# The first norm and the first experts in one block, with the late weights' transfers held by a wait

## The chip, the cores and the metric

The kernel runs as one program on the eight cores of one Trainium2 chip. Each core works on its own share of the tokens and never talks to another. The metric is the device time of the slowest core, in microseconds (us).

## The reference

Four layers run one after another on a tensor of 2 x 1024 tokens with 256 features: a mixture of experts, a causal softmax attention, a ternary feed-forward layer with its own mixture, and a linear attention. Only the first matters here. Its input is normalised, and a router picks two of eight experts for each token:

```
xn = (x - mean(x)) / sqrt(var(x) + 1e-5)
s  = xn @ gate_w.T                      # 8 scores for each token
w  = sqrt(softplus(s))
top two of (w + gate_b) -> combine weights cw[t, e] = w or 0
h_e = silu(xn @ w1_e.T) * (xn @ w3_e.T) * cw[:, e]     # 176 hidden features for each expert
y  = sum over e of h_e @ w2_e.T, plus one shared expert without a router
```

The kernel joins the eight routed experts and the shared one into a single hidden axis of 13 pieces of 128 (`JC` is 13).

## The kernel before

A core holds 1024 tokens as 8 tiles of 128, and works on them in two chunks (`NCH`) of 512 tokens, four tiles (`TPC`) each. Every engine has its own instruction list. They meet through semaphores, and at the end of each block all engines wait for each other.

**First norm** (`first_norm`, a block of its own). SyncE (SP in the profile) and ScalarE (ACT) issue the input's transfers. SP goes on to the constants `neghalf` and `identf`, and then to `w1`, `w3` (semaphore `experts_loaded`), `sel` and `w2` (`down_loaded`). ACT goes on to `gate_w` and the router's constants, of which `gate_b` is the last (`gate_loaded`). VectorE (DVE) takes the statistics of chunk 0 (L159, L197 to L205), then `split_gate` (L309 to L313), which cuts the router's weights into three bf16 parts, then the statistics of chunk 1. GpSimd (POOL) raises the variance to the power -0.5 with `neghalf` as the exponent (L239). DVE normalises (L219), TensorE (PE) turns the tiles (L250), ACT copies the high halves out as fp16 (L261), and DVE subtracts to get the low halves (L229). DVE's last instruction in the block waits for `gate_loaded` (L231).

**First experts** (`experts`, the next block). SP issues the `late` transfers at its start: `w_gate_up` (2 MB), fifteen smaller ones of the softmax layer (1.2 MB together), `w_proj`, and the last layer's weights. PE computes the router's scores (L330), then runs steps s = 0 to 32. In a step it computes gate and up for one piece (L691), and from step 5 (`LEAD`) on combine (L701), from step 7 on down (L713). ACT squares `w3` in two halves of 1.59 us each (L752; the first stands ahead of the exponential), then applies the router's functions (L337, L342, L347), then silu (L766). DVE carries the router's long chain of small operations (L362 to L417) with the products (L785) between them. `hs.power` (L604 to L612) gives the scale of the hidden values, on which `hidden` (L802) and ACT's scaling of `w2` (L775) wait. In step s, ACT's list holds silu of s, then the high half of the hidden values of s - 6 (L748), then the scaling of piece s - 5 of `w2`, and then what `beside` puts at that step.

**Beside.** `Beside` is a table of (engine, step) with extra work of later layers. At ACT step 5 stands the first cast of `w_gate_up` (`cast(0)`, L893 to L896), which waits for that transfer. PE takes its sums at step 6 (L903), and at step 7 the first fold of the rotation into `wq` (L1212), which waits for all transfers of `late_loaded`.

Of the kernel before, what the change touches and what calls it, by code (L numbers as in the profile page):

```python
# [8 lines left out]
P = 128  # L9
# [5 lines left out]
D = 256  # L15
KD = D // P
TT = TOK // P

CH = 512
# [143 lines left out]
def first_norm(k, X, PS, identf, neghalf, XH, XL, loads, route):  # L163

    nc = k.nc
    with ExitStack() as ctx:
        stats = k.stats[:, 0:TT, :]
        w = [k.sb(ctx, f"ln_w{i}", [P, TT], F32) for i in range(7)]
        mean, dif, m2, d2, v1, var, rstd = w
        XN = k.sb(ctx, "ln_xn", [P, 2, TPC, D], F32)  # L170
        stat_done = k.sem("stat_done")
        var_ready = k.sem("var_ready")
        rstd_ready = k.sem("rstd_ready")
        xn_ready = k.sem("xn_ready")
        xt_ready = k.sem("xt_ready")
        hi_ready = k.sem("hi_ready")
        evacuated = k.sem("evacuated")
        with nc.Block() as block:

            @block.sync  # L180
            def _(sp):
                k.load_sync(sp)
                for dst, src, loaded in loads:
                    sp.dma_start(dst, src).then_inc(loaded, 16)

            @block.vector
            def _(dve):
                def tokens(n):
                    dve.wait_ge(k.x_loaded[n], 32)
                    for t in range(TPC * n, TPC * (n + 1)):  # L190
                        token_stats(dve, stats, X, t, stat_done)

                def variance(n):
                    mean, dif, m2, d2, v1, var, _ = (t[:, TPC * n:TPC * (n + 1)] for t in w)
                    st, before = stats[:, TPC * n:TPC * (n + 1), :], (TPC + 6) * n + TPC
                    dve.wait_ge(stat_done, before)
                    dve.tensor_tensor(mean, st[:, :, 1], st[:, :, 4], ALU.add).then_inc(stat_done, 1)  # L197
                    dve.tensor_tensor(dif, st[:, :, 1], st[:, :, 4], ALU.subtract).then_inc(stat_done, 1)
                    dve.tensor_tensor(m2, st[:, :, 2], st[:, :, 5], ALU.add).then_inc(stat_done, 1)
                    dve.wait_ge(stat_done, before + 3)  # L200
                    dve.tensor_scalar(mean, mean, 0.5, None, ALU.mult).then_inc(stat_done, 1)
                    dve.tensor_tensor(d2, dif, dif, ALU.mult).then_inc(stat_done, 1)
                    dve.tensor_scalar(v1, m2, 1.0 / D, LN_EPS, ALU.mult, ALU.add).then_inc(stat_done, 1)
                    dve.wait_ge(stat_done, before + 6)
                    dve.scalar_tensor_tensor(out=var, in0=d2, scalar=0.25, in1=v1, op0=ALU.mult, op1=ALU.add).then_inc(var_ready, 1)  # L205

                tokens(0)
                variance(0)
                route.split_gate(dve)
                tokens(1)  # L210
                variance(1)

                def normalize(n):
                    dve.wait_ge(rstd_ready, n + 1)
                    if n >= 2:
                        dve.wait_ge(xt_ready, KD * (n - 1))
                    for j in range(TPC):
                        t = TPC * n + j
                        dve.tensor_scalar(XN[:, n % 2, j, :], X[:, t, :], mean[:, t:t + 1], rstd[:, t:t + 1],  # L219
                                          ALU.subtract, ALU.mult).then_inc(xn_ready, 1)  # L220

                normalize(0)
                for n in range(NCH):
                    if n + 1 < NCH:
                        normalize(n + 1)
                    chunk = slice(n * CH, (n + 1) * CH)
                    for d in range(KD):
                        dve.wait_ge(hi_ready, KD * n + d + 1)
                        dve.tensor_tensor(XL[:, d, chunk], PS[:, KD * (n % 2) + d, 0:CH], XH[:, d, chunk],  # L229
                                          ALU.subtract).then_inc(evacuated, 1)  # L230
                dve.wait_ge(k.gate_loaded, 16 * k.n_gate)  # L231

            @block.gpsimd
            def _(pool):
                pool.wait_ge(k.norm_loaded, 16 * k.n_norm)
                for n in range(NCH):
                    half = slice(TPC * n, TPC * (n + 1))
                    pool.wait_ge(var_ready, n + 1)
                    pool.tensor_tensor(rstd[:, half], var[:, half], neghalf[:, 0:TPC], ALU.pow).then_inc(rstd_ready, 1)  # L239

            @block.tensor
            def _(pe):
                pe.wait_ge(k.norm_loaded, 16 * k.n_norm)
                for n in range(NCH):
                    pe.wait_ge(xn_ready, TPC * (n + 1))
                    if n >= 2:
                        pe.wait_ge(evacuated, KD * (n - 1))
                    for d in range(KD):
                        for j in range(TPC):
                            mm = pe.transpose(PS[:, KD * (n % 2) + d, j * P:(j + 1) * P],  # L250
                                              XN[:, n % 2, j, d * P:(d + 1) * P], identf[:, :])
                        mm.then_inc(xt_ready, 1)

            @block.scalar
            def _(act):
                k.load_scalar(act)
                for n in range(NCH):
                    chunk = slice(n * CH, (n + 1) * CH)
                    for d in range(KD):
                        act.wait_ge(xt_ready, KD * n + d + 1)  # L260
                        act.activation(XH[:, d, chunk], PS[:, KD * (n % 2) + d, 0:CH],  # L261
                                       ACT.Copy).then_inc(hi_ready, 1)


class Route:
# [59 lines left out]
    def scores(self, pe, XH, XL, n=None):  # L325
        sel, _, _ = self.part(n)
        for t in range(sel.start, sel.stop):
            for s, src in enumerate((XH, XL)):
                for d in range(KD):
                    mm = pe.matmul(self.G2[:, t * PARTS * E:(t + 1) * PARTS * E], src[:, d, t * P:(t + 1) * P],  # L330
                                   self.gate[:, d, :, :], start=(s == 0 and d == 0), stop=(s == 1 and d == 1))
        mm.then_inc(self.scores_ready, 1)
# [282 lines left out]
def experts(k, X, PS, XH, XL, W, C, stat_done, beside, route, CWT, squared=None, late=()):  # L615
# [11 lines left out]
    with ExitStack() as ctx:  # L627
# [36 lines left out]
        with nc.Block() as block:  # L664

            if late:
                @block.sync
                def _(sp):
                    for dst, src, loaded in late:
                        sp.dma_start(dst, src).then_inc(loaded, 16)  # L670

            @block.gpsimd
            def _(pool):
                if squared is not None:
                    hs.root(pool, C["neghalf"])
                for s in range(STEPS + LEAD):
                    beside.run("pool", s, pool)

            @block.tensor
            def _(pe):  # L680
# [37 lines left out]
                if squared is not None:  # L718
                    pe.wait_ge(route.gate_ready, 1)
                route.scores(pe, XH, XL)  # L720
# [22 lines left out]
            def _(act):  # L743
# [10 lines left out]
                if squared is not None:  # L754
                    act.wait_ge(k.experts_loaded, 32)
                    square(0)
                for s in range(STEPS + LEAD):
# [11 lines left out]
                    if LEAD <= s < LEAD + JC and squared is not None:  # L769
                        c = s - LEAD  # L770
                        w2 = W["w2"][:, c, :]
                        if c == 0:
                            act.wait_ge(k.down_loaded, 32)
                            act.wait_ge(hs.ready, 1)
                        act.activation(w2, w2, ACT.Copy, scale=hs.inverse[:, c:c + 1]).then_inc(w2_ready, 1)  # L775
# [4 lines left out]
            def _(dve):  # L780
# [35 lines left out]

                if squared is not None:
                    route.chain(dve, dve.tensor_tensor(g2[:, :, :], W["gate_w"][:, :, :], W["gate_w"][:, :, :], ALU.mult))
                    dve.tensor_reduce(gs[:, :], g2[:, :, :].rearrange("p d e -> p (d e)"), X_AX, ALU.add).then_inc(gate_norm_ready, 1)
# [7 lines left out]
                square(0)  # L827
                route.choose(dve, "bi", "oh1")
# [2155 lines left out]
def moe_layer(k, X, PS, C, W, XH, XL, norm, beside, loads, late):  # L2984

    with ExitStack() as ctx:
# [4 lines left out]
        first_norm(k, X, PS, C["identf"], C["neghalf"], XH, XL, loads, route)  # L2991
        experts(k, X, PS, XH, XL, W, C, norm.stat_done, beside, route, CWT, (W2, squares_ready), late)
# [255 lines left out]
```

## Time and profile before

| | us |
|---|---|
| median of 3 runs | 577.46 (575.28 to 577.89) |
| the profiled execution's own time | 578.17 |
| its span, on the slowest core (core 6) | 576.4 |
| spans of the eight cores | 570.2 to 576.4 |
| PE busy | 509.2 |
| DVE busy | 428.3 |
| ACT busy | 356.8 |
| POOL busy | 185.7 |

A row of the timeline gives the start, the duration, the engine, the line, what is written from what, and in brackets the idle time before it with what ended it. Transfers are issued by SP or ACT (SPq, ACTq), and the time to landing runs from the issue to the semaphore. The granted clock of PE is 1.00 at 2.4 GHz and 0.50 at 1.2 GHz.

### The profile page before, as it was taken

How to read it: one execution, taken by the hardware profiler on the slowest of the kernel's cores; microseconds unless marked ns; L12 is line 12 of the kernel's file. 1: busy time of each engine (PE TensorE's matmuls, PEld its weight loads, DVE VectorE, ACT ScalarE, POOL GpSimd, SP SyncE). 2: the span in 40 equal slices, each digit the busy share in tenths (PEclk: the TensorE clock that was granted, in tenths of full speed). 3: DMA queues.
4: the chain of work that ended last, by engine and by line, in shares of the span. 5: the costliest groups of instructions: out<-in, count | busy, mean ns of one | idle time of the engine just before them, and what ended most of it. 6: DMA issues, size and time to landing. Idle time of an engine off the chain costs nothing. (4 is left out here: it accounts for less than half of the span.)

```text
span 576.4 us, 10280 instructions; the slowest of 8 cores (570.2 to 576.4 us)
## 1 busy us (share of the span) xinstructions
PE 509.2 (88%) x3814; PEld 250.1 (43%) x3814; DVE 428.3 (74%) x921; ACT 356.8 (62%) x528; POOL 185.7 (32%) x224
## 2 busy tenths in 40 slices
PE   0789999878899899999999998999987997999965
PEld 0435655441312223323323354654564554846544
DVE  4677888666898799999997637879876675664244
ACT  0657774431647587887887885673454866766724
POOL 1010102210037676776564520016602544200004
PEclk9999999995759799999999999999999999999979
DMA  7690000023310000000000000000004300000000
GB/s 215 204 289 5 1 1 1 1 52 90 94 48 1 1 1 2 1 1 2 2 2 3 1 1 1 1 1 1 1 1 103 135 1 0 1 1 2 3 0 18
DMA packets 16288, 18.63 MB, mean 32 GB/s; under 512 B 7992, under 2 KB 13784, under 8 KB 15984
## 3 DMA queue, kind: packets, MB, share of 16 engines
q1 hardware_dynamic: 14688, 17.26, 10.0%
q10 hardware_dynamic: 1552, 0.73, 0.5%
q8 instruction: 30, 0.49, 0.4%
q14 instruction: 18, 0.15, 0.1%
HBM read 16.34 MB, written 1.57 MB: 31 GB/s over the span
## 5 line engine op out<-in xcount | busy, mean ns | idle before, releaser
L1749 DVE TENSOR_REDUCE maxima<-banks 128x1 f32<-128x512 f32 x256 | 159.2, 680 | 17.5 <-PE banks L1585 16.5
L1721 ACT ACTIVATE pt<-banks 128x1024 f32<-128x1024 f32 x128 | 129.0, 1025 | 40.9 <-PE banks L1607 37.0
L1585 PE MATMUL banks<-k_stack,q_stack 48*128 48x512 f16 x256 | 89.8, 428 | 3.9 <-DVE maxima L1749 3.0
L1622 PE MATMUL banks<-pt,v_aug 128*32 128x256 f32 x1024 | 82.1, 402 | 0.0
L1607 PE MATMUL banks<-q_stack,k_stack 58*128 58x512 f16 x256 | 71.6, 403 | 0.0
L1585 PEld LDWEIGHTS banks<-k_stack,q_stack 48*128 48x128 f16 x256 | 21.0, 95 | 72.0 <-DVE maxima L1749 48.8
L1798 POOL TENSOR_TENSOR pt<-pt,own 128x512 f32<-128x512 f32 x32 | 40.7, 1279 | 23.6 <-ACT pt L1721 23.6
L691 PE MATMUL banks<-x_high,w 128*128 128x512 f16 x104 | 40.4, 389 | 1.0 <-DVE moe_s L785 0.8
L2064 PE MATMUL banks<-x_high,w 128*128 128x512 f16 x104 | 39.5, 379 | 1.2 <-DVE w_gate_up L2156 1.2
L691 PE MATMUL banks<-x_low,w 128*128 128x512 f16 x104 | 40.3, 387 | 0.0
L2064 PE MATMUL banks<-x_low,w 128*128 128x512 f16 x104 | 39.4, 379 | 0.0
L1622 PEld LDWEIGHTS banks<-pt,v_aug 128*32 128x32 f32 x1024 | 21.7, 110 | 40.6 <-issue 29.6
L995 PE MATMUL banks<-x_high,wq_ternary 128*128 128x512 f16 (+1 forms) x88 | 30.6, 357 | 2.6 <-DVE ff_h L1107 1.6
L1068 POOL TENSOR_TENSOR ff_ss<-ff_ss,ff_sq 128x512 f32<-128x512 f32 (+1 forms) x21 | 24.6, 1171 | 24.2 <-ACT ff_sq L1040 24.1
L995 PE MATMUL banks<-x_low,wq_ternary 128*128 128x512 f16 (+1 forms) x88 | 30.5, 357 | 0.0
L2124 ACT ACTIVATE w_gate_up<-banks 128x512 f32<-128x512 f32 x26 | 15.5, 595 | 24.0 <-PE banks L2064 23.8
L2084 PE MATMUL banks<-w,q_scale 128*128 128x256 bf16 x208 | 27.1, 273 | 3.7 <-DVE q_scale L2160 2.2
L1107 DVE SCALAR_TENSOR_TENSOR ff_h<-banks,ffn_scale,ff_s 128x512 f32<-128x512 f32 (+1 forms) x22 | 14.4, 653 | 20.1 <-PE banks L995 13.4
L713 PE MATMUL banks<-w,moe_h_halves 128*128 128x256 bf16 x208 | 27.1, 273 | 1.9 <-DVE moe_h_halves L793 1.5
L785 DVE TENSOR_TENSOR moe_s<-banks,moe_s 128x512 f32<-128x512 f32 x26 | 17.9, 687 | 12.0 <-ACT moe_s L766 11.4
L2156 DVE TENSOR_TENSOR w_gate_up<-banks,w_gate_up 128x512 f32<-128x512 f32 x26 | 17.9, 687 | 11.3 <-ACT w_gate_up L2124 7.8
L1018 PE MATMUL banks<-wq_ternary,ff_h_halves 128*128 128x256 bf16 x160 | 21.6, 273 | 4.4 <-DVE ff_h_halves L1077 2.8
(402 smaller groups left out, 1004.0 us busy)
## 6 DMA issues: line engine op xcount, KB each, us to landing
w<-in_w SPq DMA_DIRECT2D x3, 832.0 KB, 13.5
w_gate_up<-in_w_gate_up SPq DMA_DIRECT2D x1, 2048.0 KB, 10.3
v_aug<-in_zeros SPq DMA_DIRECT2D x4, 512.0 KB, 6.3
q_stack<-qk_parts SPq DMA_DIRECT2D x18, 64.0 KB, 2.2
w_proj<-in_w_proj SPq DMA_DIRECT2D x1, 1024.0 KB, 9.6
q_stack<-in_zeros SPq DMA_DIRECT2D x2, 512.0 KB, 7.6
k_stack<-qk_parts SPq DMA_DIRECT2D x12, 48.0 KB, 2.0
x<-in_x ACTq DMA_DIRECT2D x2, 256.0 KB, 6.1
```

The lines of the kernel that those rows point to most:

```text
L691: mm = pe.matmul(PS[:, bank, :], w[:, d, cols], src[:, d, n * CH:(n + 1) * CH], start=(d == 0 and q == 0), stop=(d == 1 and q == 1))
L713: mm = pe.matmul(Y[:, j, :], HP[:, b, part, j * P:(j + 1) * P], W["w2"][:, c, :], start=(c == 0 and part == 0 and j % 2 == 0), stop=(c == ...
L995: mm = pe.matmul(PS[:, bank, 0:CH], GU[:, d, cols_at(off + c * P, P)], src[:, d, n * CH:(n + 1) * CH], start=(d == 0 and q == 0), stop=(d ...
L1068: pool.tensor_tensor(SS[:, n % 2, :], SS[:, n % 2, :], SQ[:, b, :], ALU.add).then_inc(ss_ready, 1)
L1585: pe.matmul(PS[:, bank["max", a], :], QS[rows, pair, half * CH + i * P:half * CH + (i + 1) * P], KS[rows, pair // 2, kh * CH:(kh + 1) * CH ...
L1607: pe.matmul(PS[:, 2 * j + e, :], KS[rows, unit, s * P:(s + 1) * P], QS[rows, 2 * unit + j, half * CH:(half + 1) * CH], start=True, stop=Tr ...
L1622: mm = pe.matmul(PO[32 * g:32 * g + 32, cols], VA[:, ev % NKV, key_tile(r), :], PT[:, r % PT_BUF, g, cols], start=(st == 0 and piece == 0) ...
L1721: act.activation(PT[:, r % PT_BUF, 2 * j:2 * j + 2, :], PS[:, 2 * j:2 * j + 2, :], ACT.Exp).then_inc(exp_done, 1)
L1749: dve.tensor_reduce(M[:, p, e * TPC + i:e * TPC + i + 1, kh], PS[:, bank["max", a], :], X_AX, ALU.max).then_inc(max_done, 1)
L1798: pool.tensor_tensor(tile, tile, L["own"][:, :].unsqueeze(1).broadcast_to([P, GRP, P]), ALU.mult).then_inc(own_masked, 1)
L2064: mm = pe.matmul(PS[:, bank, :], w[:, d, cols], src[:, d, n * CH:(n + 1) * CH], start=(d == 0 and q == 0), stop=(d == 1 and q == 1))
L2084: mm = pe.matmul(Y[:, j, :], HP[:, b, part, j * P:(j + 1) * P], W["w2"][:, c, :], start=(c == 0 and part == 0 and j % 2 == 0), stop=(c == ...
```

## The change

`first_norm` opens no block any more. It returns its five engine programs, and `experts` runs them at the head of its own block. With that:

- DVE takes both chunks' statistics first. `split_gate` moves behind the normalisation of chunk 1, ahead of the subtractions of chunk 0.
- DVE's wait for `gate_loaded` moves from the norm's end to just ahead of the router's first choice.
- POOL's exponent comes from a memset of its own (128 x 4), and its wait for `neghalf` and `identf` moves behind both powers.
- PE waits for the low halves of a chunk ahead of that chunk's scores, in place of a block's end ahead of all.
- SP waits for `experts_loaded` and `gate_loaded`, and then issues the late transfers.
- ACT scales piece c of `w2` in step c + 6 in place of c + 5.

```
-def first_norm(k, X, PS, identf, neghalf, XH, XL, loads, route):
-        with nc.Block() as block:
+def first_norm(k, ctx, X, PS, identf, XH, XL, loads, route):
+    exponent = k.sb(ctx, "ln_exponent", [P, TPC], F32)
...
                 tokens(0)
                 variance(0)
-                route.split_gate(dve)
                 tokens(1)
                 variance(1)
...
         normalize(0)
         for n in range(NCH):
             if n + 1 < NCH:
                 normalize(n + 1)
+                route.split_gate(dve)
             chunk = slice(n * CH, (n + 1) * CH)
             for d in range(KD):
                 dve.wait_ge(hi_ready, KD * n + d + 1)
                 dve.tensor_tensor(XL[:, d, chunk], ..., ALU.subtract).then_inc(evacuated, 1)
-        dve.wait_ge(k.gate_loaded, 16 * k.n_gate)

     def gpsimd(pool):
-        pool.wait_ge(k.norm_loaded, 16 * k.n_norm)
+        pool.memset(exponent[:, :], -0.5).then_inc(exponent_set, 1)
+        pool.wait_ge(exponent_set, 1)
         for n in range(NCH):
             pool.wait_ge(var_ready, n + 1)
             pool.tensor_tensor(rstd[:, half], var[:, half], exponent[:, :], ALU.pow).then_inc(rstd_ready, 1)
+        pool.wait_ge(k.norm_loaded, 16 * k.n_norm)
...
+    return Engines(tensor, scalar, vector, gpsimd, sync, evacuated)

     def scores(self, pe, XH, XL, n=None, ready=None):
         for t in range(sel.start, sel.stop):
+            if ready is not None and t % TPC == 0:
+                pe.wait_ge(ready, KD * (t // TPC + 1))

 def experts(...):                      # one block for both
             @block.sync
             def _(sp):
+                head.sync(sp)
+                sp.wait_ge(k.experts_loaded, 32)
+                sp.wait_ge(k.gate_loaded, 16 * k.n_gate)
                 for dst, src, loaded in late:
                     sp.dma_start(dst, src).then_inc(loaded, 16)
# PE, ACT, DVE and POOL: head.tensor(pe), head.scalar(act), head.vector(dve), head.gpsimd(pool) first
# ACT, step s
-                    if LEAD <= s < LEAD + JC and squared is not None:
-                        c = s - LEAD
+                    if LEAD < s <= LEAD + JC and squared is not None:
+                        c = s - LEAD - 1
# DVE
                 square(0)
+                dve.wait_ge(k.gate_loaded, 16 * k.n_gate)
                 route.choose(dve, "bi", "oh1")
```

## Rows read from the trace of the kernel before

**Rows 1.** The page: span of the profiled core, and of all cores.
```profile
span 576.4 us, 10280 instructions; the slowest of 8 cores (570.2 to 576.4 us)
```

**Rows 2.** Timeline, core 6, first norm: statistics, power, gate parts, normalisation.
```profile
8.59 0.16 DVE L205 SCALAR_TENSOR_TENSOR ln_w<-ln_w,ln_w 128x4 f32<-128x4 f32 x1
9.55 0.18 DVE L309 CAST gate_parts<-gate_w 128x16 bf16<-128x16 f32 x1 [0.80 <-DMA gate_w<-in_gate_w]
...
9.78 1.03 POOL L239 TENSOR_TENSOR ln_w<-ln_w,neghalf 128x4 f32<-128x4 f32 x1 [9.35 <-DMA identf<-in_identf]
...
10.47 1.40 DVE L159 BATCH_NORM_STATS2 token_stats<-x 128x6 f32<-128x256 f32 x4
...
12.68 2.83 DVE L219 TENSOR_SCALAR ln_xn<-x,ln_w,ln_w 128x256 f32<-128x256 f32 x8
```

**Rows 3.** Timeline, core 6: low halves, the next block's start, the router's start.
```profile
15.95 0.69 DVE L229 TENSOR_TENSOR x_low<-banks,x_high 128x512 f16<-128x512 f32 x1 [0.44 <-ACT x_high L261]
...
18.51 0.69 DVE L229 TENSOR_TENSOR x_low<-banks,x_high 128x512 f16<-128x512 f32 x1 [0.16 <-ACT x_high L261]
...
21.02 0.17 DVE L818 TENSOR_TENSOR gate_squares<-gate_w 128x16 f32<-128x16 f32 x1 [1.82 <-PEq L178]
...
22.07 0.36 DVE L362 TENSOR_REDUCE rt_sc<-banks 128x64 f32<-128x192 f32 x1 [0.66 <-PE banks L330]
```

**Rows 4.** Timeline of issues, core 6; then DMA issues (w3 first): size, us to landing.
```profile
2.90 0.91 SPq L184 DMA_DIRECT2D w<-in_w  x2
...
5.30 1.08 ACTq L139 DMA_DIRECT2D gate_b<-in_gate_b  x1
...
w<-in_w SPq DMA_DIRECT2D x1, 832.0 KB, 13.5
...
gate_b<-in_gate_b ACTq DMA_DIRECT2D x1, 32.0 KB, 15.2
...
w_gate_up<-in_w_gate_up SPq DMA_DIRECT2D x1, 2048.0 KB, 10.3
```

**Rows 5.** ACT's exponential (timeline); DVE's waits, 22.0 to 39.6 us: total, times, longest.
```profile
22.94 0.26 ACT L337 ACTIVATE rt_ex<-rt_nab 128x64 f32<-128x64 f32 x1 [0.36 <-DVE rt_sp L365]
...
DVE moe_s L785 <- ACT moe_s L766: 0.4, 1, 0.4
DVE moe_s L785 <- PE banks L691: 0.3, 1, 0.3
```

**Rows 6.** Timeline, core 6, steps 5 to 7: ACT, then PE.
```profile
39.65 0.51 ACT L775 ACTIVATE w<-w,moe_inverse 128x256 bf16<-128x256 bf16 x1 [2.92 <-DVE moe_inverse L612]
40.07 0.61 ACT L893 ACTIVATE wq_ternary<-w_gate_up 128x512 bf16<-128x512 f32 x1
...
41.77 0.58 ACT L766 ACTIVATE moe_s<-banks 128x512 f32<-128x512 f32 x1
...
40.40 0.39 PE L701 MATMUL banks<-cwt,sel 128*128 128x512 bf16 x1 [0.68 <-DVE moe_h L802]
41.40 0.39 PE L903 MATMUL banks<-w_gate_up,group 128*128 128x512 bf16 x1 [0.61 <-ACT w_gate_up L895]
...
43.72 1.05 PE L713 MATMUL banks<-w,moe_h_halves 128*128 128x256 bf16 x8 [0.21 <-DVE moe_h_halves L793]
```

**Rows 7.** Timeline: last low half and the router's start, core 1, then core 7.
```profile
17.39 0.69 DVE L229 TENSOR_TENSOR x_low<-banks,x_high 128x512 f16<-128x512 f32 x1 [0.16 <-ACT x_high L261]
21.40 0.36 DVE L362 TENSOR_REDUCE rt_sc<-banks 128x64 f32<-128x192 f32 x1 [0.66 <-PE banks L330]
...
17.75 0.69 DVE L229 TENSOR_TENSOR x_low<-banks,x_high 128x512 f16<-128x512 f32 x1 [0.16 <-ACT x_high L261]
20.24 0.36 DVE L362 TENSOR_REDUCE rt_sc<-banks 128x64 f32<-128x192 f32 x1 [0.66 <-PE banks L330]
```

**Rows 8.** Windows: busy PE, PEld, DVE, ACT, POOL, granted clock, DMA; core 6, then 0.
```profile
192.00:199.00 7.00, 5.90 (x37) 1.49 (x37) 3.71 (x7) 2.89 (x3) 4.60 (x7) 0.55 0.00 1
...
192.00:199.00 7.00, 6.93 (x72) 2.33 (x72) 6.42 (x13) 5.01 (x5) 4.85 (x4) 1.00 0.01 3
```

More of the change, by code:

```diff
@@ L160, in token_stats @@
                         X[:, cols_at(t, 1), :].rearrange("p t d -> p (t d)")).then_inc(done, 1)
[L163 to L208, printed above, removed]
-                route.split_gate(dve)
[L210 to L262, printed above, removed]
@@ L323, in fields @@
         return {name: t[:, sel, :] for name, t in self.T.items()}
-    def scores(self, pe, XH, XL, n=None):
+    def scores(self, pe, XH, XL, n=None, ready=None):
         sel, _, _ = self.part(n)
         for t in range(sel.start, sel.stop):
+            if ready is not None and t % TPC == 0:
+                pe.wait_ge(ready, KD * (t // TPC + 1))
             for s, src in enumerate((XH, XL)):
@@ L612, in power, with experts @@
         dve.reciprocal(self.inverse[:, :], self.scale[:, :]).then_inc(self.ready, 1)
-def experts(k, X, PS, XH, XL, W, C, stat_done, beside, route, CWT, squared=None, late=()):
+def experts(k, X, PS, XH, XL, W, C, stat_done, beside, route, CWT, head, squared, late):
     nc = k.nc
@@ L664, in experts, with _ @@
         with nc.Block() as block:
[L666 to L670, printed above, removed]
+            @block.sync
+            def _(sp):
+                head.sync(sp)
+                sp.wait_ge(k.experts_loaded, 32)
+                sp.wait_ge(k.gate_loaded, 16 * k.n_gate)
+                for dst, src, loaded in late:
+                    sp.dma_start(dst, src).then_inc(loaded, 16)
             @block.gpsimd
             def _(pool):
+                head.gpsimd(pool)
                 if squared is not None:
@@ L716, in down @@
                     mm.then_inc(halves_used, 1)
-                if squared is not None:
-                    pe.wait_ge(route.gate_ready, 1)
-                route.scores(pe, XH, XL)
+                head.tensor(pe)
+                pe.wait_ge(route.gate_ready, 1)
+                route.scores(pe, XH, XL, ready=head.added)
                 if squared is not None:
@@ L752, in square @@
                     act.activation(W2[:, 1, d, :], W["w3"][:, d, :], ACT.Square).then_inc(squares_ready, 1)
-                if squared is not None:
-                    act.wait_ge(k.experts_loaded, 32)
-                    square(0)
+                head.scalar(act)
+                act.wait_ge(k.experts_loaded, 32)
+                square(0)
                 for s in range(STEPS + LEAD):
@@ L768, in _ @@
                         high(s - LEAD - 1)
-                    if LEAD <= s < LEAD + JC and squared is not None:
-                        c = s - LEAD
+                    if LEAD < s <= LEAD + JC and squared is not None:
+                        c = s - LEAD - 1
                         w2 = W["w2"][:, c, :]
@@ L815, in stats @@
                         token_stats(dve, k.stats, X, n * TPC + j, stat_done)
+                head.vector(dve)
                 if squared is not None:
@@ L827, in _ @@
                 square(0)
+                dve.wait_ge(k.gate_loaded, 16 * k.n_gate)
                 route.choose(dve, "bi", "oh1")
@@ L2990, in moe_layer @@
         squares_ready = k.sem("weight_squares_ready")
-        first_norm(k, X, PS, C["identf"], C["neghalf"], XH, XL, loads, route)
-        experts(k, X, PS, XH, XL, W, C, norm.stat_done, beside, route, CWT, (W2, squares_ready), late)
+        head = first_norm(k, ctx, X, PS, C["identf"], XH, XL, loads, route)
+        experts(k, X, PS, XH, XL, W, C, norm.stat_done, beside, route, CWT, head, (W2, squares_ready), late)
 def place_hidden_scale(k, beside, fs, squares, WQ, C, bank, proj, route, squared):
```

84 lines of the change are left out of this document (added).

## The prediction

> **What bounds the kernel now.** I read the page first, then the timeline of the first 45 us engine by engine, the waits, and the DMA issues. The profiled execution's span is 576.4 us on core 6, and the eight cores span 570.2 to 576.4 [rows 1]; its own time is 578.17, so 1.8 us lie around the span, and it stands 0.7 above the median of 577.46. After the first 45 us PE hardly waits in this layer, and no core depends on another, so what is saved at the start moves all that follows. The whole change lies in that start, so its own chain matters and not the busy shares.
>
> That chain is DVE's at first: statistics, powers, normalisation, low halves. DVE goes from the last variance operation of chunk 0 at 8.59 through the gate parts, which wait 0.80 us for `gate_w`, to the statistics of chunk 1 at 10.47, and normalises from 12.68 [rows 2]. The last low half starts at 18.51 and ends at 19.20. Then nothing until 21.02: DVE sits 1.82 us at the block's end, and the router's first reduction starts at 22.07 [rows 3]. What ended last there is the router's last constant: `gate_b` was issued at 5.30 and took 15.2 us, so it landed at 20.5 [rows 4]. It isn't needed until the router's first choice, some 4.6 us after the reduction.
>
> From 22 to 39.6 the chain is again DVE's. After the reduction it waits only 0.4 us for ACT and 0.3 us for PE in rows of the waits view [rows 5]. So PE's speed there changes little; the start of the reduction sets the rest.
>
> **The change part by part.**
>
> *Statistics without the gate parts between.* In an unbroken row DVE starts the next operation 0.08 us after the start of the variance operation: chunk 1's statistics start at 8.67 and not at 10.47, 1.80 us earlier. The normalisation starts at 12.68 - 1.80 = 10.88. It needs the power of chunk 0: ready to start at 8.8 and 1.03 long, done by 9.9, if it no longer waits for the constants, which held it to 9.78 [rows 2]. The second power keeps its place behind its variance. The memset on POOL stands at the very start, beside the input's transfer, and costs nothing; without that cover it would cost POOL a few tenths.
>
> *The gate parts behind the normalisation.* Five operations, of which the first starts at 9.55 and the row of them ends where the statistics start at 10.47: 0.92 to 1.0 us [rows 2]. DVE is free at about 13.7 and done with them at 14.7. The first low half would have started at 15.95 - 1.80 = 14.15, so it is 0.55 late. But the low halves come every 0.85 us (15.95 to 18.51 is three of them) and last 0.69, of which 0.16 is idle [rows 3], and adjacent ones overlap to a step of about 0.60. Three steps give back up to 0.75. The last one starts at 18.51 - 1.80 = 16.71 and ends at 17.40. Cost 0; if the slack were not there, 0.55.
>
> *The block's end goes.* PE scores chunk 0 while DVE takes chunk 1's low halves. Behind the last low half stand 16 of the 32 score matmuls. From the block's opening to the reduction is 1.05 us for 32 [rows 3]; for 16 I take 0.70, between 0.5 and 1.05. The reduction then starts at 17.40 + 0.70 = 18.10, against 22.07: **3.97 us** earlier on core 6. The two small operations for the gate's norm fit into those 0.70.
>
> *What is late next.* First `w3`: the second of the two issued in the 0.91 us from 2.90, at about 3.4, with 13.5 us to landing: 16.9 [rows 4]. ACT now has its square of `w3` ahead of the exponential. ACT's last high half ends at 16.7, the square runs 1.59 us from 16.9 to 18.5, and the exponential is wanted at 22.94 - 3.97 = 18.97 [rows 5]. That is a margin of 0.45 us, and PE's first expert matmul at 18.5 has a larger one. Second `gate_b`: the choice comes at about 22.7, behind its 20.5. So both new waits on DVE's and ACT's side are covered. Bounds for this part: 0 if it fits, 0.5 lost if `w3` lands a microsecond late.
>
> *The held transfers.* Behind SP's wait stand only the late transfers. The block's end held them to 21.0 before; the wait for `gate_loaded` holds them to 20.5. So this part moves them by 0.4 us and no more. `w_gate_up` takes 10.3 us [rows 4] and lands at 30.9; ACT's first cast now wants it at about 32.7. The fifteen behind it are 1.2 MB; at the same pace, 3.2 MB in 10.3 x 3.2/2.0 = 16.5 us, they are there at 37.1, and PE's first fold wants them at about 40. Both fit, by 1.8 and some 3 us. Cost 0.
>
> The Trainium skill speaks against holding them: its page "DMA: Bandwidth & Descriptors" (Rules for kernel authors) says to issue a transfer early and to wait for it late, so that its fixed cost lies beside computing. By that rule the idle DMA between the router's constants and the late weights would be a loss; in the rows it is one only when a landing passes the moment of its use, which I weigh as a rival below.
>
> *ACT's scaling one step later.* In step 5 ACT now goes from silu straight to the first cast and no longer waits 2.92 us for the hidden scale; the cast's three parts, which ran from 40.07 to 41.77 ahead of the next silu, move into that gap [rows 6]. Times in the frame of before: cast 36.7 to 38.5, silu of step 6 at 38.9 in place of 41.77. PE still waits for the first hidden value at 40.40 (0.68 us), but not the 0.61 us for the cast's sizes at 41.40, and its next gate matmul moves from 41.62 to 40.84. The first down stood at 43.72 behind a wait of 0.21, plus some 0.2 of drain [rows 6]: the high half is now made at 40.4, the low half ends at 41.7, and the down follows the up matmuls at once at 42.57. That is **1.15 us**. Bounds: 0, if another wait takes its place, and 1.5, all three waits (0.68 + 0.61 + 0.21). I take 1.15, since from there on PE has work without a gap. The scaling of piece c still stands a step ahead of the down that reads it.
>
> **The sum.** Core 6: 3.97 + 1.15 = 5.1 us, span 571.3, its execution 573.1. The other cores differ in the first term: it is the reduction's start less the last low half's, plus 0.41 (core 6: 22.07 - 18.51 + 0.41). Core 1 gives 21.40 - 17.39 + 0.41 = 4.42, core 7 gives 20.24 - 17.75 + 0.41 = 2.90 [rows 7], and the mean over the eight cores is 3.7. Which core is slowest differs from execution to execution, so for the median I take the mean: 577.46 - 3.7 - 1.15 = **572.6 us**, 0.8% faster. Its own range is 571.0 to 574.4.
>
> **Rivals.** A change below 0.5% (2.9 us, so a time from 574.6 to 580.3) can't be told from none.
>
> *A. The reordering on ACT gives nothing.* For it: the product chain on DVE is nearly full there. Against: DVE stands behind the late silu. Then 577.46 - 3.7 = 573.8. Chance 0.12.
>
> *B. A late landing bounds.* For it: less than half a microsecond of margin at `w3`, and the fold wants its fifteen transfers 5 us earlier. If these land 3 us later than I estimate, or `w3` 1 us, 0.5 to 1 us are lost: 573.4. Against: nothing waits for them now. Chance 0.07.
>
> *C. The granted clock decides over the slowest core.* Core 6 has a stretch of 7 us, 192 to 199, at 0.55, in which PE is busy 5.90 us; core 0 has 1.00 there [rows 8]. Such a stretch costs some 3 us, and where it falls isn't the same on any two cores. One more of them on the slowest core: 572.6 + 3 = 575.6, no change to be told. Chance 0.11. One fewer: 569.6. Chance 0.06.
>
> *D. Slower: the first cast, now ahead of silu, waits for `w_gate_up`.* ACT's list is in order, so silu of step 6, its product, and PE's step 8 stand behind that cast. Place: ACT step 5. Price: each microsecond that `w_gate_up` lands past 32.7 costs one. It takes the whole gain from 32.7 + 5.1 = 37.8 on, 17 us after its issue, and a landing at 41.5 gives 577.46 + 3.7 = 581.2. For it: 2 MB are wanted 4 to 5 us earlier and issued only 0.4 us earlier. Against: 10.3 us measured. Chance 0.03.
>
> *E. The change doesn't do what it says.* If the merged block still waits for the constants' landing at 20.5 somewhere ahead of the scores, only the 0.5 us behind it and the ACT term are left: 577.46 - 1.65 = 575.8. Against: the only waits for them are SP's and DVE's at the choice. Chance 0.03.
>
> **Numbers.** The forecast has 0.58, A 0.12, B 0.07, C 0.11 and 0.06, D 0.03, E 0.03. Low: the case with one slow stretch fewer, 569.6; high: up to C's 575.6 and E's 575.8. Faster by over 0.5%: the forecast, A, B and the good half of C, less a tail of each past 574.6: 0.80. Within 0.5%: 0.15. Slower: 0.05.
>
> **What would show it.** Right: chunk 1's statistics follow chunk 0's variance without a gap; normalisation near 10.9; the reduction near 18.1 on core 6 and the exponential 0.9 behind it; `w_gate_up` issued near 20.5; the cast ahead of silu of step 6; PE's wait for the cast gone; the first fold near 40. Wrong: an idle time on ACT ahead of the square or the cast with a transfer as its end, a wait of PE for the low halves above 0.9 us between the two score groups, or cores whose start is 5 us earlier and whose spans are not.

## The result, and the profile after

| | before | changed |
|---|---|---|
| median, us | 577.67 (4 runs) | 571.54 (4 runs) |
| ratio, with its 95% interval | | 0.989 (0.985 to 0.993) |
| the same in two later comparisons | | 0.992 (0.988 to 0.996), 0.991 (0.989 to 0.994) |
| spans of the eight cores, profiled execution | 570.2 to 576.4 | 565.4 to 569.2 |
| mean of the eight spans | 572.6 | 567.4 |

The kernel is 0.8 to 1.1% faster; 572.6 us was forecast, 0.8%. One of the four runs of the changed kernel was at 626 us, with one die at a low clock; it stands in the median (571.33 without it) and is left out of the ratio, and such runs occur with the kernel before as well.

First the timeline of the changed kernel on core 6, the core whose rows stand ahead of the prediction. Line numbers are those of the changed kernel: L202 was L205, L215 was L219, L226 was L229, L361 was L362, L768 was L766, L897 was L893, L1216 was L1212. In the variants further down, lines can stand a few numbers off.

```profile
8.17 0.16 DVE L202 SCALAR_TENSOR_TENSOR ln_w<-ln_w,ln_w 128x4 f32<-128x4 f32 x1
8.84 1.41 DVE L159 BATCH_NORM_STATS2 token_stats<-x 128x6 f32<-128x256 f32 x4 [0.51 <-DMA x<-in_x]
11.06 2.83 DVE L215 TENSOR_SCALAR ln_xn<-x,ln_w,ln_w 128x256 f32<-128x256 f32 x8
13.81 0.17 DVE L306 CAST gate_parts<-gate_w 128x16 bf16<-128x16 f32 x1
14.72 2.01 DVE L226 TENSOR_TENSOR x_low<-banks,x_high 128x512 f16<-128x512 f32 x3
16.90 0.69 DVE L226 TENSOR_TENSOR x_low<-banks,x_high 128x512 f16<-128x512 f32 x1 [0.16 <-ACT x_high L256]
18.29 0.36 DVE L361 TENSOR_REDUCE rt_sc<-banks 128x64 f32<-128x192 f32 x1 [0.41 <-PE banks L329]
...
8.49 1.01 POOL L235 TENSOR_TENSOR ln_w<-ln_w,ln_exponent 128x4 f32<-128x4 f32 x1 [7.66 <-DVE ln_w L202]
...
17.64 0.23 PE L329 MATMUL banks<-gate_parts,x_high 128*128 128x24 bf16 x2 [0.91 <-DVE x_low L226]
...
19.17 0.26 ACT L336 ACTIVATE rt_ex<-rt_nab 128x64 f32<-128x64 f32 x1 [0.83 <-DVE rt_sp L364]
...
20.31 0.34 SPq L671 DMA_DIRECT2D w_gate_up<-in_w_gate_up  x1
...
32.90 0.62 ACT L897 ACTIVATE wq_ternary<-w_gate_up 128x512 bf16<-128x512 f32 x1
35.16 0.60 ACT L768 ACTIVATE moe_s<-banks 128x512 f32<-128x512 f32 x1 [0.45 <-PE banks L693]
37.18 0.49 ACT L777 ACTIVATE w<-w,moe_inverse 128x256 bf16<-128x256 bf16 x1
...
36.67 0.39 PE L703 MATMUL banks<-cwt,sel 128*128 128x512 bf16 x1 [0.68 <-DVE moe_h L804]
36.90 0.38 PE L907 MATMUL banks<-w_gate_up,group 128*128 128x512 bf16 x1
38.84 1.04 PE L715 MATMUL banks<-w,moe_h_halves 128*128 128x256 bf16 x8
39.93 1.03 PE L1216 MATMUL banks<-rope_q,wq 128*128 128x256 f32 x4
```

The statistics of chunk 1 follow chunk 0's variance, but with a wait of 0.51 us for the second half of the input that [rows 2] could not show, since there it had landed while DVE waited for `gate_w`. The power starts at 8.49 and waits for DVE alone. The last low half of [rows 3] at 18.51 is at 16.90, and the reduction follows it by 1.39 us and not by 3.56. Of [rows 6], the cast has moved ahead of silu, silu comes 0.5 us behind it, ACT no longer waits for the hidden scale, and PE goes from combine to the cast's sums without the wait of 0.61. The first fold, 45.07 before, starts at 39.93: 5.14 us earlier. Of these, 0.42 are no part of the change: this core's input was there at 6.03 and not at 6.45.

One row crosses a sign of being wrong. PE waits 0.91 us between its two groups of scores, and the prediction put the sign at above 0.9 us. On every core the reduction still follows the last low half by 1.35 to 1.39 us, where 1.39 was forecast, so the sign was set too near: the last low half ends at 17.59 and PE's second group starts at 17.64, and no time is lost between them.

The span of core 6 fell by 9.4 us, not by 5.1. The windows view of the changed kernel for the stretch of [rows 8] (busy PE, PEld, DVE, ACT, POOL, then granted clock) shows where most of the rest lies:

```profile
192.00:199.00 7.00, 6.68 (x73) 1.99 (x69) 6.84 (x14) 5.44 (x7) 4.07 (x6) 1.00 0.00 0
```

The stretch at 0.55 isn't there in this execution. Core 6's mean granted clock was 0.951 over 576.4 us and is 0.958 over 567.0, which makes 28.2 and 23.8 us short of full speed; this estimate of 4.4 us is about what 9.4 has above 5.1. So a single core's span is a poor measure of a change of this size, and the slowest of eight a worse one. I therefore took seven marks from each core's timeline and used their means over the eight cores. They cut the start into terms, each free of the clock of later stages. Every row is one profiled execution. In us:

| kernel | first statistics to normalisation | to last low half | to reduction | to product 0 | to hidden scale's inverse | to first fold | first fold at | mean span |
|---|---|---|---|---|---|---|---|---|
| before | 6.78 | 5.80 | 3.28 | 6.49 | 10.89 | 5.76 | 44.48 | 572.6 |
| changed | 5.02 | 5.84 | 1.37 | 6.49 | 10.81 | 4.38 | 39.50 | 567.4 |
| the same again (a1) | 5.04 | 5.80 | 1.37 | 6.49 | 10.82 | 4.38 | 39.35 | 569.4 |
| the same again (a2) | 4.95 | 5.80 | 1.35 | 6.49 | 10.81 | 4.51 | 39.55 | 567.3 |
| e1 scaling in step c + 5 | 4.98 | 5.82 | 1.36 | 6.49 | 10.90 | 5.81 | 40.97 | 568.9 |
| e2 gate parts between | 6.99 | 5.71 | 1.35 | 6.49 | 10.81 | 4.34 | 41.26 | 568.6 |
| e3 no hold | 4.96 | 5.78 | 1.37 | 10.65 | 12.61 | 4.34 | 45.34 | 571.5 |
| e4 two blocks | 4.88 | 5.81 | 2.18 | 6.50 | 10.96 | 4.34 | 40.37 | 568.6 |
| e5 before, scaling later | 6.52 | 5.76 | 3.12 | 6.49 | 10.82 | 4.34 | 42.53 | 570.1 |
| e6 w_gate_up last | 5.04 | 5.80 | 1.36 | 6.50 | 10.82 | 10.44 | 45.39 | 573.4 |
| e7 squares on POOL | 4.96 | 5.77 | 2.65 | 8.71 | 10.92 | 4.34 | 43.08 | 571.7 |
| e8 hold for w1, w3 only | 4.96 | 5.84 | 1.37 | 7.16 | 11.00 | 4.34 | 40.24 | 567.2 |
| e9 power waits for constants | 5.46 | 5.79 | 1.36 | 6.50 | 10.76 | 4.35 | 39.86 | 567.5 |
| e10 square ahead of product | 5.06 | 5.75 | 1.36 | 7.08 | 11.76 | 4.34 | 40.92 | 568.2 |

Three terms change and the others stand within 0.1: 1.76, 1.91 and 1.38 us. The fold comes 4.98 us earlier and the mean span is 5.2 shorter.

A mean span from one execution can mislead: a1's, of the same kernel, is 2 us longer than the others. The eight spans are known for every execution, so here are their means over all executions that the ratios use. Each group was measured beside its own kernel before; the standard error of a mean of the eight spans is 0.1 to 0.3 us.

| group | kernel | executions | mean of the eight spans | mean of the slowest core |
|---|---|---|---|---|
| 1 | before | 22 | 572.6 | 575.0 |
| 1 | changed (a1) | 9 | 567.6 | 570.7 |
| 1 | e1 | 9 | 569.4 | 573.0 |
| 1 | e2 | 10 | 569.1 | 572.2 |
| 1 | e4 | 9 | 568.4 | 570.7 |
| 2 | before | 25 | 572.1 | 574.1 |
| 2 | e3 | 10 | 572.3 | 574.8 |
| 2 | e5 | 10 | 570.6 | 572.6 |
| 2 | e6 | 7 | 573.2 | 575.0 |
| 2 | e7 | 10 | 571.3 | 574.1 |
| 3 | before | 15 | 572.3 | 574.4 |
| 3 | changed (a2) | 8 | 567.1 | 569.7 |
| 3 | e8 | 9 | 567.4 | 572.4 |
| 3 | e9 | 4 | 567.6 | 569.5 |
| 3 | e10 | 4 | 568.1 | 570.2 |

The changed kernel is 5.0 and 5.2 us shorter in this measure, so the start's gain arrives at the end.

### The profile page after: what moved, and what is told of

It is laid out like the page before. It is cut to its first block and busy times, and to the rows that moved or that the text cites. A ratio compares the mean times of both kernels' runs of the same rounds, so it can differ in the third digit from the quotient of the medians.

```text
span 569.2 us, 10253 instructions; the slowest of 8 cores (565.4 to 569.2 us)
## 1 busy us (share of the span) xinstructions
PE 503.5 (88%) x3796; PEld 249.5 (44%) x3814; DVE 428.0 (75%) x921; ACT 356.8 (63%) x528; POOL 185.8 (33%) x225
## 5 line engine op out<-in xcount | busy, mean ns | idle before, releaser
L1626 PE MATMUL banks<-pt,v_aug 128*32 128x256 f32 x1024 | 80.8, 396 | 0.1
L2128 ACT ACTIVATE w_gate_up<-banks 128x512 f32<-128x512 f32 x26 | 15.5, 596 | 24.0 <-PE banks L2068 23.8
## 6 DMA issues: line engine op xcount, KB each, us to landing
w<-in_w SPq DMA_DIRECT2D x3, 832.0 KB, 12.4
```

The lines of the kernel that those rows point to most:

```text
L1626: mm = pe.matmul(PO[32 * g:32 * g + 32, cols], VA[:, ev % NKV, key_tile(r), :], PT[:, r % PT_BUF, g, cols], start=(st == 0 and piece == 0) ...
```

## The experiments

My theory: four independent terms, the statistics' order, the block's end with the constants' wait in it, ACT's order, and a hold that changes nothing against before. Its rivals: the gains overlap; the input bounds; the hold costs; something else bounds that chain.

**The changed kernel again (a1, a2).** The measure for the two comparisons.

> The changed kernel once more, beside its variants. Both theories: mean of the eight spans 567 to 568 us, the median some 5.5 us under the kernel before; the router's first reduction 1.37 us behind the start of the last low half on every core, first fold 4.3 to 4.4 us behind the inverse scale.

> The changed kernel once more, as the measure for the three beside it: the router's first reduction about 12.2 us behind the first statistics, product 0 6.45 us behind the reduction, the inverse scale 10.8 us behind product 0, the first fold 4.34 behind that.

Medians 572.77 and 571.83 against 577.48 and 576.61 of the kernel before. The marks' means repeat within 0.1 us, but for the fold term of a2 (4.51 against 4.38). The mean span of a1's profiled execution is 2 us longer: cores 4 and 5 took 575 us at a mean clock of 0.93 and the other six 567 to 568. And in a2, core 2 shows what rival B had in mind, in PE's waits (total, times, longest):

```profile
PE banks L1216 <- DMA k_high<-in_k_rows: 1.1, 1, 1.1
```

There the last of the fifteen small late transfers landed just ahead of 40.42, where the fold starts, and the core's fold term is 5.63 where 4.34 is usual. It happened on single cores only (core 3 of the first execution and core 2 of a1 lost 0.3), and is the 0.13 by which a2's mean fold term is above the other two. The prediction's other sign shows too: on three of the 24 cores of these three executions ACT waited 0.2 to 1.0 us for `w3` ahead of its square. From the reduction to product 0 these cores still took 6.49 to 6.50 us, so it cost nothing.

**e1: ACT's scaling back.**

```
-                    if LEAD < s <= LEAD + JC and squared is not None:
-                        c = s - LEAD - 1
+                    if LEAD <= s < LEAD + JC and squared is not None:
+                        c = s - LEAD
```

> The changed kernel with ACT's scaling of w2 back in step c + 5. Theory (the later scaling frees ACT for the cast and the next silu, and PE for its step): from the inverse scale to the first fold 5.8 us again in place of 4.34, and the spans 1.4 us longer, nothing else moved. Rival (the 1.4 us came from the earlier start, for example from weights or casts that are there sooner): 4.3 us as in the changed kernel and equal spans.

The fold term is 5.81 again, and of the other terms none moves by over 0.1; over all executions the mean of the spans is 1.7 us longer than a1's, the median 2.2. The theory holds. ACT's timeline on core 1, and behind the dots PE's, show the old order's waits back:

```profile
36.01 0.51 ACT L777 ACTIVATE w<-w,moe_inverse 128x256 bf16<-128x256 bf16 x1 [2.92 <-DVE moe_inverse L611]
36.43 0.61 ACT L897 ACTIVATE wq_ternary<-w_gate_up 128x512 bf16<-128x512 f32 x1
...
38.13 0.58 ACT L768 ACTIVATE moe_s<-banks 128x512 f32<-128x512 f32 x1
...
37.76 0.39 PE L907 MATMUL banks<-w_gate_up,group 128*128 128x512 bf16 x1 [0.61 <-ACT w_gate_up L899]
...
40.97 0.38 PE L703 MATMUL banks<-cwt,sel 128*128 128x512 bf16 x1
41.43 1.10 PE L1216 MATMUL banks<-rope_q,wq 128*128 128x256 f32 x4
```

The fold starts 0.46 us behind combine here and 0.22 behind it in the changed kernel (39.71 and 39.93 on core 6). The fold also waits for the scales that DVE writes in step 6 (`scale_ready`), and in the old order these end later than combine: in the kernel before DVE's row is

```profile
44.24 0.68 DVE L909 TENSOR_SCALAR q_scale<-banks 128x512 bf16<-128x512 f32 x1
```

and ends at 44.92, 0.15 ahead of the fold at 45.07; in e1 it ends 0.15 ahead too. In the changed kernel it ends at 39.26, long before combine. That is the quarter microsecond that the forecast's 1.15 lacked: up to the first down, measured from the inverse scale, the gain is 1.16.

**e5: the same edit on the kernel before, alone.**

> The kernel before with ACT's scaling one step later and nothing else. Theory (the terms are independent): from the inverse scale to the first fold 4.34 us in place of 5.76, spans 1.4 us shorter. Rival (the cast, moved ahead of the silu, waits for w_gate_up in this kernel, where it is issued no earlier): under 1 us.

Fold term 4.34 against 5.76; median 574.71 against 576.50, ratio 0.997 (0.995 to 0.999), and the mean of the spans 1.5 us shorter. So ACT's term is the same with and without the merged block.

**e2: the gate parts between the statistics.**

```
         variance(0)
+        route.split_gate(dve)
         tokens(1)
...
                 normalize(n + 1)
-                route.split_gate(dve)
```

> The changed kernel with the five gate-part operations back between the two chunks' statistics. Theory (1.65 us of the gain is this order): normalisation starts 1.7 us later against the first statistics, and the first reduction too, since the last low half loses nothing to the gate parts behind the normalisation; spans 1.5 to 1.8 us longer. Rival (the second half of the input bounds anyway, as its waits of 0.2 to 1.3 us on five cores suggest): normalisation under 1 us later, spans under 1 us longer.

The first term is 6.99, some 2.0 us longer, and the next 0.1 shorter: the gate parts behind the normalisation cost 0.1 us at most. The rival's cap didn't show, because with the gate parts first the wait for `gate_w` comes back, and at 0.9 to 2.6 us it is longer than the wait for the input. The fold is 1.7 to 1.9 later and the mean of the spans 1.5; the median, 573.50 against a1's 572.77, can't tell it.

**e4: two blocks, without the constants' wait at the end of the first.** The head's five programs stand in a block of their own, and the block of the experts follows.

> The changed kernel with the norm in a block of its own again, but no engine waits for the router's constants at its end. It tells the block's end by itself from the wait for the constants. Theory: both cost; the reduction comes 0.5 (end of block) plus 1.05 (all 32 score matmuls behind it) behind the end of the last low half, 2.2 us behind its start: 0.9 us more than in the changed kernel, and 1.0 less than the 3.28 of the kernel before, which the constants cost. Rival (the end of a block is free when all engines are done, only the constants held it): 1.4 to 1.7 us and spans equal to the changed kernel's.

2.18 us from the last low half to the reduction, against 1.37 and 3.28: the block's end costs 0.8 and the constants' wait 1.1. On core 1 (DVE's timeline):

```profile
17.67 0.69 DVE L226 TENSOR_TENSOR x_low<-banks,x_high 128x512 f16<-128x512 f32 x1 [0.16 <-ACT x_high L256]
18.68 0.18 DVE L838 TENSOR_TENSOR gate_squares<-gate_w 128x16 f32<-128x16 f32 x1 [0.32 <-PEq L663]
...
19.82 0.36 DVE L361 TENSOR_REDUCE rt_sc<-banks 128x64 f32<-128x192 f32 x1 [0.75 <-PE banks L329]
```

The block's end itself is only 0.32 us of idle time. The rest is that all 32 score matmuls now stand behind it, where the merged block has 16 of them beside the low halves. The mean of the spans is 0.8 us longer than a1's; the median, 572.94, is a1's within noise.

**e9: POOL's power waits for the constants, as before.**

> The changed kernel with POOL's wait for neghalf and identf ahead of both powers again. Theory: the constants land at 8.3 to 10.7 us, the first power ends 1.1 us behind, and the normalisation wants it at 10.6 on the mean, 4.95 to 5.0 us behind the first statistics; so it is 0 to 0.5 us later, on the cores where the constants land late against the input. Rival: nothing, the second half of the input covers it.

The first term is 5.46 in place of 4.95 to 5.04, so this one wait is some 0.4 us of the 1.76 on the mean; the fold is 0.3 to 0.5 later. Over the four executions the mean of the spans is 0.5 us longer than a2's; the median (571.80 against a2's 571.83) shows nothing of it.

**e3: no hold.**

```
                 head.sync(sp)
-                sp.wait_ge(k.experts_loaded, 32)
-                sp.wait_ge(k.gate_loaded, 16 * k.n_gate)
                 for dst, src, loaded in late:
```

> The changed kernel without SP's two waits: the late transfers are issued from about 5 us on, right behind w2. Theory (transfers of two queues share the same engines, so 2 MB issued at 5 us push back what is issued by ACT at the same time): the router's constants land at 22 us or later in place of 19 to 20, w2 perhaps too; the choice waits on DVE if they pass 22.7, and each microsecond past it lengthens the spans. Input, w1 and w3 land as before, since they are ahead in SP's queue. I expect the constants at 22 to 25 us and spans 0 to 2 us longer. Rival (the hold costs, since DMA idles for about 2 us and the weights come later than they could): spans shorter by up to 1 us.

Right in kind, far off in size: median 577.25 against 576.50 of the kernel before, so all the gain is gone. On the eight cores DVE waited 3.5 to 5.1 us for `gate_b`. DVE's row of the first choice on core 6, behind the dots PE's and DVE's waits, and then the issue of the constants' last transfer with its landing time:

```profile
28.31 0.23 DVE L392 TENSOR_TENSOR rt_bi<-rt_wt,gate_b 128x64 f32<-128x64 f32 x1 [4.72 <-DMA gate_b<-in_gate_b]
...
PE banks L691 <- DVE moe_s L785: 4.8, 1, 4.8
DVE moe_scale_tmp L585 <- PE banks L577: 1.4, 1, 1.4
...
gate_b<-in_gate_b ACTq DMA_DIRECT2D x1, 32.0 KB, 21.9
```

`gate_b`, 32 KB issued on ACT's queue at 6.34, took 21.9 us beside the 2 MB that SP issued at 6.33; in the changed kernel it takes 13.5 to 15.8. Product 0 is 4.2 us later. Then 1.8 us more are lost up to the hidden scale: PE stood still for 4.8 us, and its matmuls, 0.215 us apart before the wait, are 0.43 apart behind it, so that DVE waits for PE's norms. The Trainium skill has both halves of this: "DMA: Bandwidth & Descriptors" (Issuing engines are not separate DMA queues) says that transfers of all issuing engines run on the same 16 DMA engines and interleave, and the trace agrees; its rule to issue early, weighed in the prediction, loses here.

**e8: hold for w1 and w3 alone.**

> The changed kernel whose SP waits for w1 and w3 alone ahead of the late transfers, not for the router's constants. Without any hold gate_b took 21.9 us to land and the choice waited 4.7 us. Theory (what must be ahead is w_gate_up's 2 MB; issued at 16 us it competes with the constants only for their last few us): gate_b lands at 20 to 22 us, before the choice wants it at 22.4, and the spans stay as they are. Rival (any overlap of the 2 MB with the constants' small packets pushes them past the choice): gate_b after 23 us, choice and fold 1 to 3 us later.

The late transfers start at 15.8 us on the mean and not at 19.8. On seven cores no term changes, and `gate_b` takes 13.0 to 14.8 us. On core 2 it takes 22.6, DVE waits, and the core ends last; these are DVE's wait and two rows of the spans view (core, span, mean clock):

```profile
DVE rt_bi L392 <- DMA gate_b<-in_gate_b: 5.7, 1, 5.7
...
core 1: 565.8 us, clock 0.958
core 2: 572.2 us, clock 0.953
```

Its runs reach from 569.8 to 578.9, median 575.03 against a2's 571.83. Over all executions the mean of the spans is a2's within noise (567.4 and 567.1), and the slowest core is 2.7 us longer (572.4 and 569.7). So both theories are true on different cores, and the slowest core decides: the wait for `gate_loaded` is worth nothing on most cores, and 3 us in the median. In eight of the ten executions the slowest core stood above 571 us, and it was core 2, 3, 4 or 5. What picks it is open: on core 7 of the profiled one `gate_b` was issued at the same time as on core 2, 4.8, and took 14.6 us.

**e6: w_gate_up behind the small late transfers.**

> The changed kernel with w_gate_up issued behind the fifteen smaller late transfers. It tests how near the forecast's slower case is: the cast stands ahead of silu in ACT's in-order list. Estimate: w_gate_up lands at some 20 + 16.5 = 36.5 us in place of 30, the cast is wanted at 33 to 33.5, so ACT waits about 3 us in step 5 and the spans grow by about 3 us minus the 0.5 that silu had to spare. Rival (another wait covers it): ACT's wait shows, but the first fold comes less than 1 us later.

The fold term is 10.44, 6.1 us longer, twice what I expected; median 577.86 against 576.50 of the kernel before. On core 2, SP's issues and ACT's wait:

```profile
18.97 0.33 SPq L671 DMA_DIRECT2D wq<-in_wq  x1
26.95 0.33 SPq L671 DMA_DIRECT2D w_gate_up<-in_w_gate_up  x1
...
ACT wq_ternary L897 <- DMA w_gate_up<-in_w_gate_up: 5.7, 1, 5.7
```

My estimate went by bytes alone. The fifteen small transfers take SP 8 us to issue, so `w_gate_up` starts at 27 and lands at about 39. The slower case of the forecast is real: it makes this kernel slower than before by 0.3% (0.1 to 0.4), once the cast waits.

**e7: the squares of w1 on POOL, idle at that time.**

```
                 head.gpsimd(pool)
+                pool.wait_ge(k.experts_loaded, 32)
+                for d in range(KD):
+                    pool.tensor_tensor(squared[0][:, 0, d, :], W["w1"][:, d, :], W["w1"][:, d, :], ALU.mult)...
...
-                square(0)
...
-                square(1)
```

> The changed kernel with the two squares of w1 (1.02 us each on DVE, in the chain from the router's reduction to the hidden scale) on POOL, which is idle there. Theory (that chain is DVE's and sets the pace to the hidden scale): the inverse scale comes up to 2 us earlier against the reduction, less what silu holds product 0 (0.4 us now), and the spans 1 to 2 us shorter. Rival (ACT's table loads or PE's norms, which need the squares, bound instead; or POOL slows DVE while both run): under 0.5 us.

The rival in its last form: fold 3.6 us later, median 576.47, as with the kernel before (576.50). POOL's two squares and DVE's operations beside them on core 2:

```profile
15.01 5.88 POOL L678 TENSOR_TENSOR weight_squares<-w 128x1664 bf16<-128x1664 bf16 x2 [4.18 <-DMA w<-in_w]
...
15.60 2.40 DVE L824 TENSOR_TENSOR gate_squares<-gate_w 128x16 f32<-128x16 f32 x1
18.04 0.17 DVE L825 TENSOR_REDUCE gate_norm<-gate_squares 128x1 f32<-128x16 f32 x1
18.12 0.35 DVE L361 TENSOR_REDUCE rt_sc<-banks 128x64 f32<-128x192 f32 x1
18.51 2.46 DVE L362 SCALAR_TENSOR_TENSOR rt_nab<-rt_sc 128x64 f32<-128x64 f32 x1
```

`gate_squares` took 0.17 us on DVE in the other kernels and 2.40 here: it ends when POOL's first square ends, as near as POOL's row tells (two operations in 5.88 us). The reductions between, with one input, kept their times. This is what the Trainium skill's "GPSIMD Engine Reference" (Specifications) says of POOL's SBUF interface, shared with DVE, with contention for DVE instructions with two SBUF inputs; what it costs here is the rest of a POOL operation of 2.9 us.

**e10: DVE's second square ahead of product 0.**

> The changed kernel with DVE's second square of w1 ahead of product 0, where DVE waits 0.4 us for ACT's silu. Theory A (DVE's chain is what counts): the inverse scale comes up to 0.4 us sooner against the reduction. Theory B (PE's step 3 and the norms behind it stand on product 0, and the hidden scale on the norms): product 0 is 0.6 us later, PE starts step 3 0.6 later, DVE's bound waits for the norms, and the inverse scale comes 0 to 0.3 us later. I expect B by a small margin.

B, but larger than expected: product 0 is 0.6 later, the inverse scale 1.5. Six of the eight cores take 11.9 to 12.4 us from product 0 to the inverse scale, and cores 1 and 3 only 10.6. PE's granted clock tells them apart (windows view, 24 to 28 us, core 0 and then core 1; the clock is the last but two):

```profile
24.00:28.00 4.00, 3.92 (x35) 1.88 (x35) 2.57 (x9) 1.72 (x3) 0.00 (x0) 0.57 0.92 332
...
24.00:28.00 4.00, 2.94 (x14) 1.19 (x13) 3.76 (x11) 3.99 (x5) 0.00 (x0) 1.00 0.98 295
```

PE waited 2.5 us for product 0 on core 0, as on the other five, and 1.1 on core 1. Matmuls at 1.2 GHz behind that wait delay the norms, and DVE waits 2.1 us for them on core 0. No variant here is faster than the changed kernel by more than the noise.

## Why the prediction was right, point by point

- **The statistics' order, 1.80 us.** Measured 1.76 on the mean (6.78 to 5.02), but by a sum that the forecast did not have. Core 6, from which the 1.80 was taken, had the shortest wait for `gate_w` of all cores; on the others the gate parts held DVE for up to 2.8 us. Against that stands a wait that I listed nowhere, for the second half of the input: 0.2 to 1.3 us on six cores. That the two misses cancel on the mean is luck; on core 6 itself the term fell by 1.20 only. Nor is the mean sharp: in e5, which starts as the kernel before does, the term is 6.52. POOL's own exponent is 0.4 of it (e9), and e2 puts the whole order at 1.8 to 2.0.
- **The gate parts behind the normalisation, 0.** Measured 0.04, at most 0.1 by e2. Right, and for the stated reason: the low halves catch up.
- **The block's end: 1.39 from the last low half to the reduction.** Measured 1.37, where it was 3.28. The forecast's 0.70 for the 16 matmuls was a choice between 0.5 and 1.05, and it hit. E4 splits the 1.91 into 1.1 for the constants' wait and 0.8 for the block's end, which is mostly lost overlap.
- **The square of w3 ahead of the exponential, covered by 0.45 us.** Covered on every core: the reduction to product 0 is 6.49 before and after. The margin was not 0.45 but 0.83 on core 6, and nothing on core 2 of a1 and of a2, where `w3` came late.
- **The choice's wait, covered.** Yes, with the hold in place. What I didn't say is that this cover depends on the hold: without it the constants pass the choice by 3.5 to 5.1 us.
- **The hold, 0 against before.** Right as a difference (late transfers issued at 19.8 on the mean, 20.3 before). But it is the change's most valuable line within the merged block: without it 5.8 us at the fold are lost (e3). The merge removes a hold that the block's end gave for nothing, and the wait puts it back.
- **ACT's order, 1.15.** Too small: 1.38 to 1.47 (before against changed, e1, e5). The mechanism is as forecast; the fold's second wait, for DVE's scales, was missed.
- **Landings "by 1.8 and some 3 us" early.** The first holds (`w_gate_up` took 11.0 us on core 6 and nothing waits). The second was wrong for its working: 37.1 was worked out from bytes, while SP issued the last of the fifteen only at 30.31 on core 6, ten microseconds behind `w_gate_up`, and on one core it landed just ahead of 40.42. Rival B happened on three of the 24 cores, for 0.3 to 1.3 us.
- **The sum.** Forecast 4.85 on the mean core; 4.98 at the fold, 5.2 in the mean span. The median moved by 6.1 in the first comparison, 4.7 and 4.8 in the later ones. The first interval (0.985 to 0.993) holds the later two as well, so the 6.1 is no finding of its own. Whether stretches of low clock made it larger, as rival C has it, the runs don't show.

## What to carry to other kernels

A block's end does more than cost its idle time: it holds back transfers and keeps work from overlapping. Whoever removes it should write down what it ordered, and put back by a wait the part that mattered, here 2 MB kept off the DMA engines until a 32 KB constant has landed. Measure a change at the start of a long kernel by the distance between marks near the edit, on all cores: the marks of the changed kernel repeat within 0.13 us in three executions, those that hang on a landing in the kernel before within 0.3, where the slowest core's span moves by several. And an in-order engine's list is worth a look wherever one instruction waits for a value that the next doesn't need: moving one operation by one step gave over a quarter of this gain.

## What the hardware showed unexpectedly

A small transfer beside a large one on the other queue took 21.9 us (core 6 of e3; 19.1 to 21.9 on the eight cores) and 22.6 us (core 2 of e8), in place of 12.6 to 16.2 in the changed kernel's three executions, though it was issued within 0.01 us of the large one in e3 and 10.6 us ahead of it in e8. A two-input operation of 16 columns on DVE took 2.40 us in place of 0.17 while POOL ran a two-input bf16 operation. And PE's clock behind a wait of 2.5 us (e10, granted clock 0.57 from 24 to 28 us on core 0) or 4.8 us (e3, matmuls 0.43 us apart) was at 1.2 GHz, behind one of 1.1 us not (1.00 on core 1). Behind the wait of 1.9 us that the changed kernel shows on three cores the granted clock stayed at 1.00, and the term behind it is 10.8 on all.
